# A Mamba state sum taken by accumulating transposes, with tokens on partitions

### What does this kernel compute?

```python
delta = softplus(xc @ W_dt + b_dt)                 # xc: 256 inner features
deltaA = exp(delta[..., None] * A)                 # 16 states for each inner feature
dx = delta * xc
def step(s, t):
    dA_t, dx_t, B_t, x_t = t
    s = dA_t * s + dx_t[:, :, None] * B_t[:, None, :]
    y = jnp.einsum('bdn,bn->bd', s, B_t) + Dp * x_t  # the sum over the 16 states
    return (s, y)
y = ys * silu(z)
return y @ W_out
```

### What does the change do?

The sum over states is taken with the state tile as the loaded operand and the identity as the moving one, in the transposing mode, four 128-token blocks for each state, all accumulating in the same bank. `ps_y` then holds tokens on partitions. ACT copies it to SBUF (`copy_y`), PE transposes it back into `bank_b` (`turn_y`), and DVE multiplies from there. `take_y` moves from steps 3 and 11 to 9 and 13, the residual add from 10 to 11, one z product from 12 to 13 with its copy from 13 to 14, and `y_gated` has one buffer in place of two.

```diff
@@ -730,7 +730,8 @@
         delta = m.sb("delta", [P, 2, DI, UC])
         dx = m.sb("dx", [P, 2, DI, UC])
         states = m.sb("states", [P, NSC, GS, UC])
-        y_gated = m.sb("y_gated", [P, 2, DI, UC])
+        y_t = m.sb("y_t", [P, UC])
+        y_gated = m.sb("y_gated", [P, DI, UC])
 
         zeros_ready, decay_zeroed = m.sem("zeros_ready"), m.sem("decay_zeroed")
         a_exp_ready, a_ready = m.sem("a_exp_ready"), m.sem("a_ready")
@@ -744,10 +745,10 @@
 
         (xt_ready, z0_ready, z1_ready, z0_copied, z1_copied, c0_ready, c1_ready, xc_ready, gate_ready,
          bm_ready, dt0_ready, dt1_ready, dt_abs, dt_relu, dt_exp, dt_ln, delta_ready, dx_ready, dx_copied,
-         y_taken, out_ready, x_ready) = (m.sem(n) for n in (
+         y_copied, y_turned, y_taken, out_ready, x_ready) = (m.sem(n) for n in (
              "xt_ready", "z0_ready", "z1_ready", "z0_copied", "z1_copied", "c0_ready", "c1_ready", "xc_ready",
              "gate_ready", "bm_ready", "dt0_ready", "dt1_ready", "dt_abs", "dt_relu", "dt_exp", "dt_ln",
-             "delta_ready", "dx_ready", "dx_copied", "y_taken", "out_ready", "x_ready"))
+             "delta_ready", "dx_ready", "dx_copied", "y_copied", "y_turned", "y_taken", "out_ready", "x_ready"))
         block = ctx.enter_context(nc.Block())
 
         @block.sync
@@ -852,10 +853,10 @@
 
             def take_y(u, ph, h):
 
-                dve.wait_ge(reduced, u * NI + (h + 1) * NJ)
+                dve.wait_ge(y_turned, DI * u + h + 1)
                 dve.wait_ge(gate_ready, u + 1)
-                after(dve, out_ready, u - 1)
-                nc.vector.tensor_tensor(y_gated[:, ph % 2, h, :], ps_y[:], z_gate[:, ph, h, :],
+                after(dve, out_ready, u)
+                nc.vector.tensor_tensor(y_gated[:, h, :], bank_b[:], z_gate[:, ph, h, :],
                                         ALU.mult).then_inc(y_taken, 1)
 
             def add_out(u):
@@ -869,9 +870,9 @@
 
             def body(u, ph, first, last):
                 for k in range(NI):
-                    if k == 3 and not first:
+                    if k == 9 and not first:
                         take_y(u - 1, (ph + 3) % 4, 1)
-                    if k == 11:
+                    if k == 13:
                         take_y(u, ph, 0)
                     if k + 2 in DVE_DRIVES:
                         drive(u, ph, k + 2)
@@ -884,7 +885,7 @@
                         take_delta(u + 1, (ph + 1) % 4, 0)
                     if k == 9 and not last:
                         take_delta(u + 1, (ph + 1) % 4, 1)
-                    if k == 10 and not first:
+                    if k == 11 and not first:
                         add_out(u - 1)
 
             over_units(dve, body, 4)
@@ -904,7 +905,7 @@
                 bank, sem = ((bank_a, z0_ready), (bank_b, z1_ready))[h]
                 pe.wait_ge(xt_ready, u + 1)
                 if h == 1:
-                    after(pe, x_ready, u - 2)
+                    after(pe, y_taken, DI * (u - 2) + 1)
                 mm(seqs(bank[:]), w_in[:, (DI + h) * P:(DI + h + 1) * P], xt[:, :, TAPS - 1:TAPS - 1 + SEQ],
                    True, True).then_inc(sem, 1)
 
@@ -938,19 +939,35 @@
             def reduce(u, ph, k):
                 h, j = divmod(k, NJ)
                 if j == 0:
-                    after(pe, y_taken, DI * u + h)
-                    mm(ps_y[:], d_diag[:, h, :], xc[:, ph % 2, h, :], True, False)
+                    after(pe, y_copied, DI * u + h)
+                    for t in range(TU):
+                        nc.tensor.matmul(ps_y[:, t * P:(t + 1) * P], xc[:, ph % 2, h, t * P:(t + 1) * P],
+                                         d_diag[:, h, :], start=t == 0, stop=False, skip_group_check=True)
                 pe.wait_ge(read_out, u * NI + k + 1)
                 for g in range(GS):
-                    op = mm(ps_y[:], consts["ident"][:], states[:, k % NSC, g, :], False, j == NJ - 1 and g == GS - 1)
+                    for t in range(TU):
+                        op = nc.tensor.matmul(ps_y[:, t * P:(t + 1) * P], states[:, k % NSC, g, t * P:(t + 1) * P],
+                                              consts["ident"][:], start=False, stop=j == NJ - 1 and g == GS - 1,
+                                              is_transpose=True, skip_group_check=True)
                 op.then_inc(reduced, 1)
 
-            def project_out(u, ph, last):
+            def turn_y(u, h, last):
+
+                pe.wait_ge(y_copied, DI * u + h + 1)
+                if h == 0:
+                    after(pe, x_ready, u)
+                else:
+                    pe.wait_ge(delta_ready, DI * NU if last else DI * (u + 2) + 1)
+                for t in range(TU):
+                    op = nc.tensor.transpose(bank_b[:, t * P:(t + 1) * P], y_t[:, t * P:(t + 1) * P],
+                                             consts["ident"][:])
+                op.then_inc(y_turned, 1)
+
+            def project_out(u):
                 pe.wait_ge(y_taken, DI * (u + 1))
-                pe.wait_ge(delta_ready, DI * NU if last else DI * (u + 2) + 1)
                 for j in range(TU):
                     for h in range(DI):
-                        op = mm(bank_b[:, j * P:(j + 1) * P], y_gated[:, ph % 2, h, j * P:(j + 1) * P], w_out[:, h, :],
+                        op = mm(bank_b[:, j * P:(j + 1) * P], y_gated[:, h, j * P:(j + 1) * P], w_out[:, h, :],
                                 h == 0, h == DI - 1)
                 op.then_inc(out_ready, 1)
 
@@ -986,12 +1003,16 @@
                     if k == 6 and not last:
                         dt_matrix(u + 1, (ph + 1) % 4, 1)
                     if k == 8 and not first:
-                        project_out(u - 1, (ph + 3) % 4, last)
+                        turn_y(u - 1, 1, last)
+                    if k == 9 and not first:
+                        project_out(u - 1)
+                    if k == 12:
+                        turn_y(u, 0, last)
                     if k == 10 and is_unit(u + 2):
                         transpose(u + 2)
                     if k == 11 and is_unit(u + 2):
                         z_matrix(u + 2, 0)
-                    if k == 12 and is_unit(u + 2):
+                    if k == 13 and is_unit(u + 2):
                         z_matrix(u + 2, 1)
                     if k == 14 and is_unit(u + 2):
                         conv(u + 2, 0)
@@ -1001,8 +1022,8 @@
             over_units(pe, body, 4)
             for k in range(NI - LAG, NI):
                 reduce(NU - 1, (NU - 1) % 4, k)
-            pe.wait_ge(x_ready, NU - 1)
-            project_out(NU - 1, (NU - 1) % 4, True)
+            turn_y(NU - 1, 1, True)
+            project_out(NU - 1)
 
         @block.scalar
         def _(act):
@@ -1065,6 +1086,11 @@
                 act.wait_ge(dx_ready, u + 1)
                 after(act, dve_driven, u * NVD + h * FIRST_HALF)
                 nc.scalar.copy(ps_dx[:], dx[:, ph % 2, h, :]).then_inc(dx_copied, 1)
+
+            def copy_y(u, h):
+                act.wait_ge(reduced, u * NI + (h + 1) * NJ)
+                after(act, y_turned, DI * u + h)
+                nc.scalar.copy(y_t[:], ps_y[:]).then_inc(y_copied, 1)
 
             def exps(u, ph, k):
                 h, j = divmod(k, NJ)
@@ -1098,6 +1124,10 @@
                         exps(u, ph, k + 1)
                     elif not last:
                         exps(u + 1, (ph + 1) % 4, 0)
+                    if k == 2 and not first:
+                        copy_y(u - 1, 1)
+                    if k == 11:
+                        copy_y(u, 0)
                     if k == 2 and not last:
                         silu(u + 1, (ph + 1) % 4)
                     if k == 5:
@@ -1108,7 +1138,7 @@
                         copy_xt(u + 2)
                     if k == 12 and is_unit(u + 2):
                         copy_z(u + 2, (ph + 2) % 4, 0)
-                    if k == 13 and is_unit(u + 2):
+                    if k == 14 and is_unit(u + 2):
                         copy_z(u + 2, (ph + 2) % 4, 1)
                     if last:
                         continue
@@ -1122,6 +1152,7 @@
                         copy_dx(u + 1, (ph + 1) % 4, 0)
 
             over_units(act, body, 4)
+            copy_y(NU - 1, 1)
 
 
 
```

### What did one profiled run look like?

The page is one execution under the profiler, slowest core; times in us unless marked ns, Lnnn a source line. Parts: engine busy times, 40 slices in busy tenths (PEclk is TensorE's granted clock), DMA queues, the critical chain, the costliest instruction groups (busy, mean ns, idle before and its releaser), DMA issues. The chain is left out here.

```text
span 1357.4 us, 15347 instructions
## 1 busy us (share of the span) xinstructions
PE 1129.1 (83%) x3680; PEld 596.7 (44%) x3680; DVE 1185.3 (87%) x1495; ACT 792.5 (58%) x1397; POOL 1145.4 (84%) x787
## 2 busy tenths in 40 slices
PE   5999999677678988989889889798898897977576
PEld 3767666455433343333333334333333333423355
DVE  4999999767459999999999999999999999899576
ACT  3444444267566657667566566675665666643475
POOL 5887888467249999999999999999999999999464
PEclk9999999879789999999999999998999999989799
DMA  4000000000033203023032030230321303300011
GB/s 173 2 0 0 0 0 0 1 1 0 0 125 125 97 28 126 15 111 125 1 125 102 24 125 15 110 125 1 125 76 49 125 1 124 126 0 0 16 47 62
DMA packets 14808, 78.26 MB, mean 58 GB/s; under 512 B 2849, under 2 KB 3617, under 8 KB 6433
## 3 DMA queue, kind: packets, MB, share of 16 engines
q1 hardware_dynamic: 14752, 77.70, 14.4%
HBM read 72.98 MB, written 4.72 MB: 57 GB/s over the span
## 5 line engine op out<-in xcount | busy, mean ns | idle before, releaser
L797 POOL TENSOR_TENSOR mamba_states<-mamba_states,mamba_b_all 128x1024 f32<-128x1024 f32 x256 | 597.4, 2359 | 30.0 <-DVE mamba_states L850 29.8
L850 DVE TENSOR_TENSOR_SCAN mamba_states<-mamba_decay,mamba_states 128x1024 f32<-128x1024 f32 x256 | 577.3, 2274 | 11.8 <-ACT mamba_decay L1076 11.6
L897 PE MATMUL mamba_ps_y<-mamba_states,ident 128*128 128x512 f32 x1024 | 497.3, 616 | 41.5 <-POOL mamba_states L797 41.4
L1076 ACT ACTIVATE mamba_decay<-mamba_delta,mamba_a_neg 128x510 f32<-128x510 f32 x512 | 331.0, 680 | 200.5 <-DVE mamba_states L850 198.3
L897 PEld LDWEIGHTS mamba_ps_y<-mamba_states,ident 128*128 128x128 f32 x1024 | 192.9, 195 | 304.8 <-issue 213.2
L840 DVE TENSOR_TENSOR mamba_states<-mamba_ps_dx,mamba_b_all 128x1024 f32<-128x1024 f32 x176 | 211.7, 1204 | 13.1 <-ACT mamba_ps_dx L1067 12.7
L791 POOL TENSOR_TENSOR mamba_states<-mamba_dx,mamba_b_all 128x1024 f32<-128x1024 f32 x80 | 188.6, 2358 | 0.1
L552 PE MATMUL att_ps_sum<-att_kv,att_triangle 128*128 128x288 f32 x512 | 142.1, 410 | 18.0 <-POOL att_kv L422 17.2
L422 POOL TENSOR_TENSOR att_kv<-att_qk,att_v_one 128x1152 f32<-128x1152 f32 x64 | 137.7, 2172 | 9.0 <-DVE att_qk L465 7.6
L552 PEld LDWEIGHTS att_ps_sum<-att_kv,att_triangle 128*128 128x128 f32 x512 | 91.4, 191 | 49.6 <-POOL att_kv L422 21.6
L897 PE MATMUL mamba_ps_y<-mamba_xc,mamba_d_diag 128*128 128x512 f32 x64 | 43.0, 759 | 70.7 <-DVE mamba_y_gated L858 70.7
(11 more groups left out here) (124 smaller groups left out, 1544.8 us busy)
## 6 DMA issues: line engine op xcount, KB each, us to landing
mamba_b_all<-b_rows SPq DMA_DIRECT2D x64, 1024.0 KB, 7.8
out_x<-x_res SPq DMA_DIRECT2D x16, 256.0 KB, 2.0
x_res<-in_x SPq DMA_DIRECT2D x1, 3584.0 KB, 13.9
x_res<-in_x SPq DMA_DIRECT2D x1, 512.0 KB, 3.7
conv_w<-in_conv_w SPq DMA_DIRECT2D x1, 512.0 KB, 4.2
b_rows<-mamba_b_t SPq DMA_DIRECT2D x16, 32.0 KB, 1.6
w_in<-in_W_in SPq DMA_DIRECT2D x1, 256.0 KB, 9.8
w_dt<-in_W_dt SPq DMA_DIRECT2D x1, 256.0 KB, 9.7
```

What stands on the lines that cost most here:

```text
L797: nc.gpsimd.tensor_tensor(states[:, k % NSC], states[:, k % NSC], b_all[:, ph % 2, GS * j:GS * (j + 1), :], ALU.mult).then_inc(read_out, 1)
L850: nc.vector.tensor_tensor_scan(flat, decay[:, k % ND].rearrange("p n s t -> p (n s t)"), flat, 0.0, ALU.mult, ALU.add).then_inc(scanned, 1)
L897: return nc.tensor.matmul(out, lhsT, rhs, start=start, stop=stop)
L1076: op = nc.scalar.activation(decay[:, k % ND, g, :, 1:SEQ], seqs(delta[:, ph % 2, h, :])[:, :, 1:SEQ], ACT.Exp, scale=a_neg[:, h, n:n + 1])
```

### How fast was the old version?

| | before |
|---|---|
| median of 3 runs | 1358.42 us |
| the profiled execution's own time | 1359.26 us |
| its span | 1357.4 us |
| mean granted PE clock | 0.956 |
| PE busy | 1129.1 us (83%) |
| DVE busy | 1185.3 us (87%) |
| ACT busy | 792.5 us (58%) |
| POOL busy | 1145.4 us (84%) |
| POOL product with B (`read`), 256 times | 2359 ns each |
| DVE scan, 256 times | 2274 ns each |
| PE records into `ps_y` from the states, 1024 | 616 ns each, 497.3 us busy |
| ACT exponentials, 512 | 680 ns each |
| DVE gating product, 32 | 680 ns each |

### What was expected?

It took POOL and DVE, working in step, to bound the Mamba stage. At +0.2 us a unit, 3 us over 16, plus 1.5 us at the stage's end: 1358.4 + 4.5 = 1363 us, 8 in 10 between 1345 and 1385.

### Faster or slower?

The kernel now needs 4.0% more time.

The changed kernel takes 1413.66 us (median of 4 runs, 1410.1 to 1415.6) against 1358.38 us (4 runs): a ratio of 1.0403, 95% interval 1.0382 to 1.0424, 55.3 us slower. The forecast was 1363 us with 1385 as its upper end.

The account below looks back on a forecast made before the run.

Parts of the forecast that it names:

- the eight transposes of a step cost PE about half of its four records of 512 columns: PE's sum over states: a step falls from 1.88 to about 1.1 us, giving PE back some 12 us a unit.
- the relief of PE is worth DVE's wait for the sum, 1.0 us a unit: DVE before its gating product: it loses its wait for the sum, 9.4 us over nine units, 1.0 us a unit.
- the strongest case on the faster side: DVE keeps all of its 1.0 us a unit, ACT's shorter waits hide the copies: 1345 us; faster had 0.30.
- ACT's copy of the second half, ahead of its SiLU, makes a scan wait for its decays: ACT around SiLU: a 0.59 us copy against 0.5 us of slack; DVE, 1.2 us earlier, waits until about 733.2.
- the gating product, moved to a later step, costs there only its own time: DVE later in the unit, where POOL follows each scan closely: the product, 0.69 us, is paid there.
- The risk named: PE behind the copy: idles, runs at the lower clock, turns and projections come late, 1 to 1.5 us a unit.
- The net of gains and losses, +0.2 us a unit: Whole unit: about 0.7 us lost, as much or more gained where DVE waited longer for PE; counted as +0.2 us.

### Why was the prediction wrong?

The main cause: DVE, one of the two engines that carry the Mamba stage, waits before its gating product for the sum, which now goes through a copy by ACT and a turn by PE first. That wait is 71.0 us in the changed kernel and 22.0 before, 49.0 of the 54.3 us by which the spans differ; with PE's turn of the first half moved one step earlier and nothing else, it fell by 25.7 us and the kernel by 24.0 (1413.7 to 1389.7 us).

- That the eight transposes of a step cost PE about half of its four records of 512 columns: right. Eight started within 0.88 us, against 1.72 for the four records, and the sum's busy time fell by 11.0 us a unit, where 12 was forecast. PE as a whole was busy only 6.7 us less a unit, not some 10.5 (12 less 1.5 for diagonal and turns), as other work of it ran at the lower clock: a record of the second delta product took 592 ns on average before and 1008 after. The Trainium skill, "TensorE: Matmul & The Clock Gate", Terms, says that the transposing mode is four times faster for FP32. This trace shows less: a transpose of 128 columns follows its predecessor after 0.11 us, and eight products of 128 columns, each two records, took about 2 us, 0.24 from one to the next, a factor of about 2.2.
- That the relief of PE is worth DVE's wait for the sum, 1.0 us a unit: the wrong wait. The transposing sum alone, without copy and turn (its output is another one), took 1338.4 us against 1358.9. DVE's wait for the sum hardly moved, 22.0 to 20.6 us; its waits for ACT's decays and drive copies fell from 24.3 to 5.8, and ACT's own waits for z products from 27.9 to 9.4. The forecast had a gain of this size only as the strongest case on the faster side, at 1345 us.
- That ACT's copy of the second half, ahead of its SiLU, makes a scan wait for its decays: right. In 14 of the 16 units a scan waited 1.40 to 1.50 us, against a forecast of about 1.3, and the waits for decays rose from 11.6 to 21.6 us in all.
- That the gating product, moved to a later step, costs there only its own time: the step that failed. It counted the product's 0.69 us and put the wait for the turned sum at nothing. In fact DVE waited at both places, 1.58 and 2.67 us in one unit, 71.0 us in all over 32 products; the first halves have 40.6 us of it, where they had 0.4 before. What was left out is the chain: ACT copies the first half only at its step 11, PE stands 7.0 us for it, and then does a diagonal, three reductions, a set of transposes and a z product before the turn. With the plain sum in place of the transposing one and copy and turn kept, this queue is longer, and the kernel took 1464.4 us, 106 above the kernel before.
- The risk named, that a relieved PE works at the lower clock behind the copy and costs 1 to 1.5 us a unit: real, and of that size. The granted clock was 0.65 in the stretch that ends in the turn, 0.50 (the lower level, 1.2 GHz) in its first 4 us; with added products that keep PE busy until the copy the clock was 1.00 there and the kernel took 1389.7 us, 24 less, 1.5 us a unit. It was put only into the upper end of the range when it belonged in the sum. But a low mean clock alone is no cost: it was 0.879 in the fastest kernel of all, the one with the transposing sum alone.
- The net of gains and losses, +0.2 us a unit: far too small, as it had no term for that wait. Measured over 16 units it is 3.4 us a unit.

Left open: how the growth of the wait divides between the turn's place and the clock, since with either remedy the wait of the first halves nearly goes (11.0 and 8.2 us) and no run had both; and what the copy would cost without a turn, since the run for it let DVE read both operands from SBUF and each product took 2142 ns instead of 690, beside POOL's own accesses. The second halves' turn has the clock in it too: with the first half's turn moved, the gating product waited 0.94 us in a unit where the delta product ahead of the turn took 2.62 us on PE, and 2.62 us where it took 3.62. Why the clock falls there in every other unit isn't explained. The other moves of the change, the single buffer for the gated halves among them, were not tried by themselves.

### What carries over to other kernels?

A step that is handed to another engine cost, in this kernel, what stood ahead of it in that engine's program (7.4 us from the copy to the turn), not its own duration (0.60 us): follow the chain of copy, idle PE, queued work and turn, and put it on the timeline beside the engine that must have the result. An engine with slack can still hold the path by when it hands things over, in both directions: relieving PE gave 20 us here, and adding the way through ACT and PE, with the steps moved for it, took 75. When a chain of this kind is cut, look for all waits of the bound engine, not the largest one; moving copy and turn earlier took 45 us from one and gave 21 to two others. And read such a wait in more than one unit: that of the second halves was 0.94 us in one and 2.62 in the next.

### What did the hardware show beyond that?

- In the changed kernel PE worked at the lower clock behind an idle stretch of 7.0 us (granted clock 0.50 over the next 4 us) and also behind one of 3.5 us (0.60 over the next 7 us, and four records of 512 columns in 3.62 us instead of 1.88). In the kernel before, behind 3.5 us of idling, the clock was 0.72 over 3 us and the diagonal still took 1.12 us. With copy and turn but plain products it fell behind 6.4 us: the diagonal took 2.07 us against 1.13.
- Adding some 4.3 us of unused PE work a unit, in the time in which PE waits for the copy, made the changed kernel 24 us faster.
- A DVE product of 128x512 with both operands in SBUF took 2142 ns on average beside a busy POOL, and 690 with one in PSUM; the POOL instruction that met it took 2.80 us instead of 2.36. The three such products that began while POOL was idle took 0.66 to 0.69 us.
